# q and k parts kept in two 32-bit pieces instead of three bf16 ones, and attention products of 48 rows in halves of the TensorE array

### What does this kernel compute?

```
x = L0_attn_x                                  # (8, 1024, 256)
xn = (x - mean) / sqrt(var + 1e-5)
q, k, v = xn @ Wq.T, xn @ Wk.T, xn @ Wv.T      # 16 heads of 16
q, k = q*cos + rotate_half(q)*sin, k*cos + rotate_half(k)*sin
scores = einsum('bqhd,bkhd->bhqk', q, k) / 4
scores = where(later key, -inf, scores)
s = (softmax(scores) @ v) @ Wo.T
xr = xn / norm(xn) * sqrt(256) * norm_gamma    # input of the expert block
logits = einsum('bnd,esd->bnes', xr, slots_normed)
slots = einsum('bnd,bnes->besd', xr, softmax(logits, axis=n))
...
x = x + s * silu(expert block)
... (second layer, untouched)
```

### What was edited?

Projection. The RMS-normalised tokens are no longer made by VectorE with their gamma, nor turned. A factor per token, rho, is kept in SBUF; ScalarE makes the natural layout from it, the turned copy is that of the normal tokens, and dispatch applies rho as the scale of its logit copy and gamma in its slots (in a scalar_tensor_tensor that takes the place of a tensor_scalar). The rotation is split anew: GpSimd does one product with sin over 512 columns, VectorE the product with cos from PSUM and the sum. q and k are turned once in 32 bits (4 transposes in place of 12), and split after that into two parts of type float32r: ScalarE's copy is the high one, VectorE's difference the low one. v is stored without its padding, which GpSimd adds in the attention phase.

Attention. A head's product has 3 x 16 = 48 rows (51 with the maxima) of float32r. Heads of even number lie on partitions 0 to 63, those of odd number on 64 to 127, and their matmuls use only that half of the array's rows. A causal mask is two bf16 matmuls of 64 rows and 128 and 64 columns, in place of one of 128 rows. TensorE's order alternates one parity of a score unit with one maximum unit, and the maxima run 23 units ahead: of 40 units of a step, the first 23 are made two steps before the scores that use them. There are 4 buffers for the exponentials in place of 3, and q, k and v are loaded three steps ahead in place of two.

```diff
...
-        turn = ph.sb("turn", [P, 4, 4, P])
-        qk = ph.sb("qk", [P, 2, 2 * D])
+        turn = ph.sb("turn", [P, 4, 2, P])
+        qk_sw = ph.sb("qk_sw", [P, 2, 2 * D])
         ra = ph.sb("ra", [P, 2, 2 * D])
-        rb = ph.sb("rb", [P, 2 * D])
+        rb = ph.sb("rb", [P, 2, 2 * D])
         roped = ph.sb("roped", [P, 2, 2 * D])
-        rest = ph.sb("rest", [P, 2, 2 * D])
-        parts = ph.sb("parts", [P, 2, 3, 2 * D], BF16)
-        vp = ph.sb("vp", [P, 4, H, VP])
-        part_t = ph.sb("part_t", [P, 2, 2, 3, 2, QT * P], BF16)
+        vt = ph.sb("vt", [P, 4, D])
+        part_t = ph.sb("part_t", [P, 2, 2, 2, 2, QT * P], F32R)
         tr = [ph.ps(f"tr{u}", [P, 4, P]) for u in range(2)]
         pqk = [ph.ps(f"pqk{u}", [P, 2 * D]) for u in range(2)]
         pv = [ph.ps(f"pv{u}", [P, 512]) for u in range(2)]
-        tb = ph.ps("tb", [P, 2, 2, 4, P], BF16)
+        tb = [ph.ps(f"tb{u}", [P, 2, 2, P]) for u in range(2)]
...
+                sp.dma_start(v_c[b, :, :, i].rearrange("g p n -> p g n"),
+                             vt[:, u].rearrange("p (g n) -> p g n", g=G)).then_inc(stored[u].sem, 16)
...
+            def times_sin(t, b, i):
+                u = i % 2
                 gp.wait_ge(*qk_copied(t + 1))
-                gp.wait_ge(*rope_done(t))
-                table = lambda a, part, n: a[:, i:i + 1, part].broadcast_to((P, 2 * H, n))
-                gp.tensor_tensor(bh[:, :, lo], qs[:, :, hi], table(sin, lo, DH // 2), ALU.mult)
-                gp.tensor_tensor(bh[:, :, hi], qs[:, :, lo], table(sin, hi, DH // 2), ALU.mult).then_inc(sin_done.sem, 1)
-                gp.wait_ge(*sin_done(t + 1))
-                gp.wait_ge(*cos_done(t + 1))
-                gp.wait_ge(*rest_done(t - 1))
-                gp.wait_ge(*part0_done(t - 1))
-                gp.tensor_tensor(roped[:, u], ra[:, u], rb[:, :], ALU.add).then_inc(rope_done.sem, 1)
-
-            staggered(gp, ALL, [(5, rope), (1, roots)], R)
+                gp.wait_ge(*rope_done(t - 1))
+                gp.tensor_tensor(heads(rb[:, u]), heads(qk_sw[:, u]), sin[:, i:i + 1, :].broadcast_to((P, 2 * H, DH)),
+                                 ALU.mult).then_inc(sin_done.sem, 1)
+
+            staggered(gp, ALL, [(1, roots), (5, times_sin)], R)
...
+            def keep_hi(t, b, i):
+                ac.wait_ge(*parts_turned(t + 1))
+                ac.wait_ge(*parts_stored[i // QT](b))
+                ac.activation(part_t[:, i // QT, :, 0, :, (i % QT) * P:(i % QT + 1) * P], tb[i % 2][:, :, :, :],
+                              ACT.Copy).then_inc(hi_done.sem, 1)
 
             def copy_turned(t, b, i):
                 ac.wait_ge(*turned(t + 1))
                 ac.wait_ge(*stored[i % 4](quarter(b, i)))
                 ac.wait_ge(*projected(t - 3))
-                ac.activation(turn[:, i % 4], tr[i % 2][:, :, :], ACT.Copy).then_inc(turn_copied.sem, 1)
+                ac.activation(turn[:, i % 4], tr[i % 2][:, 0:2, :], ACT.Copy).then_inc(turn_copied.sem, 1)
+
+            def scale_rms(t, b, i):
+                ac.wait_ge(*rho_done(t + 1))
+                ac.wait_ge(*stored[i % 4](quarter(b, i)))
+                ac.activation(xrn[:, i % 4], xn[:, i % 2], ACT.Copy, scale=rho[:, bass.ds(t, 1)]).then_inc(xr_done.sem, 1)
 
             def copy_qkv(t, b, i):
                 u = i % 2
                 ac.wait_ge(*projected(t + 1))
-                ac.wait_ge(*rope_done(t - 1))
-                ac.activation(qk[:, u], pqk[u][:, :], ACT.Copy).then_inc(qk_copied.sem, 1)
+                ac.wait_ge(*sin_done(t - 1))
+                ac.activation(heads(qk_sw[:, u])[:, :, lo], heads(pqk[u][:, :])[:, :, hi], ACT.Copy)
+                ac.activation(heads(qk_sw[:, u])[:, :, hi], heads(pqk[u][:, :])[:, :, lo], ACT.Copy).then_inc(qk_copied.sem, 1)
                 ac.wait_ge(*stored[i % 4](quarter(b, i)))
-                ac.activation(vp[:, i % 4, :, 0:DH], pv[u][:, 0:D].rearrange("p (h d) -> p h d", d=DH),
-                              ACT.Copy).then_inc(v_copied.sem, 1)
-
-            def first_part(t, b, i):
-                ac.wait_ge(*rope_done(t + 1))
-                ac.wait_ge(*parts_turned(t - 1))
-                ac.activation(parts[:, i % 2, 0], roped[:, i % 2], ACT.Copy).then_inc(part0_done.sem, 1)
-
-            def copy_k(t, b, i):
-                ac.wait_ge(*parts_turned(t + 1))
-                ac.wait_ge(*parts_stored[i // QT](b))
-                ac.activation(part_t[:, i // QT, 1, :, :, (i % QT) * P:(i % QT + 1) * P].rearrange("p c e t -> p (c e) t"),
-                              tb[:, 1].rearrange("p a b t -> p (a b) t")[:, 0:6], ACT.Copy).then_inc(k_copied.sem, 1)
-
-            staggered(ac, ALL, [(6, middle_part), (3, copy_turned), (7, copy_k), (5, first_part), (4, copy_qkv)], R)
+                ac.activation(vt[:, i % 4], pv[u][:, 0:D], ACT.Copy).then_inc(v_copied.sem, 1)
+
+            staggered(ac, ALL, [(7, keep_hi), (3, copy_turned), (4, copy_qkv), (2, scale_rms)], R)
...
             def transpose(t, b, i):
                 pe.wait_ge(*xn_done(t + 1))
                 pe.wait_ge(*turn_copied(t - 1))
                 for c in range(2):
-                    pe.transpose(tr[i % 2][:, c], xn[:, i % 2, c * P:c * P + P], ident[:, :])
-                pe.wait_ge(*xr_done(t + 1))
-                for c in range(2):
-                    mm = pe.transpose(tr[i % 2][:, 2 + c], xrn[:, i % 4, c * P:c * P + P], ident[:, :])
+                    mm = pe.transpose(tr[i % 2][:, c], xn[:, i % 2, c * P:c * P + P], ident[:, :])
                 mm.then_inc(turned.sem, 1)
 
             def project(t, b, i):
                 u = i % 2
                 pe.wait_ge(*turn_copied(t + 1))
-                pe.wait_ge(*v_copied(t - 1))
+                pe.wait_ge(*cos_done(t - 1))
                 for c in range(2):
                     pe.matmul(pqk[u][:, :], turn[:, i % 4, c], w_t[:, c, 0:2 * D], start=c == 0, stop=c == 1)
+                pe.wait_ge(*v_copied(t - 1))
                 for c in range(2):
                     mm = pe.matmul(pv[u][:, 0:D], turn[:, i % 4, c], w_t[:, c, 2 * D:3 * D], start=c == 0, stop=c == 1)
                 mm.then_inc(projected.sem, 1)
 
             def turn_parts(t, b, i):
-                pe.wait_ge(*part2_done(t + 1))
-                pe.wait_ge(*q_copied(t))
-                pe.wait_ge(*k_copied(t))
+                u = i % 2
+                pe.wait_ge(*rope_done(t + 1))
+                pe.wait_ge(*lo_done(t - 1))
                 for qc in range(2):
-                    for c in range(3):
-                        for e in range(2):
-                            at = qc * D + e * P
-                            ce = c * 2 + e
-                            mm = pe.transpose(tb[:, qc, ce // 4, ce % 4], parts[:, i % 2, c, at:at + P], ident_bf[:, :])
+                    for e in range(2):
+                        at = qc * D + e * P
+                        mm = pe.transpose(tb[u][:, qc, e], roped[:, u, at:at + P], ident[:, :])
                 mm.then_inc(parts_turned.sem, 1)
 
             staggered(pe, ALL, [(7, turn_parts), (3, transpose), (4, project)], R)
...
                 u = i % 2
                 ve.wait_ge(*rs_done(t + 1))
                 ve.wait_ge(*turned(t - 1))
+                ve.wait_ge(*xr_done(t - 1))
                 ve.tensor_scalar(xn[:, u], xt[:, i % 4], mv[:, u, 0:1], rs[:, u, 0:1], ALU.subtract, ALU.mult) \
                     .then_inc(xn_done.sem, 1)
-                ve.wait_ge(*xr_done(t - 1))
-                ve.tensor_scalar(xs[:, u], xt[:, i % 4], mv[:, u, 0:1], rs[:, u, 1:2], ALU.subtract, ALU.mult) \
-                    .then_inc(xs_done.sem, 1)
-
-            def scale(t, b, i):
-                ve.wait_ge(*xs_done(t + 1))
-                ve.wait_ge(*stored[i % 4](quarter(b, i)))
-                ve.tensor_tensor(xrn[:, i % 4], xs[:, i % 2], gam[:, :], ALU.mult).then_inc(xr_done.sem, 1)
+
+                ve.scalar_tensor_tensor(out=rho[:, bass.ds(t, 1)], in0=rs[:, u, 1:2], scalar=v2[:, u, 0:1],
+                                        in1=rs[:, u, 0:1], op0=ALU.mult, op1=ALU.mult).then_inc(rho_done.sem, 1)
 
             def times_cos(t, b, i):
                 u = i % 2
                 ve.wait_ge(*qk_copied(t + 1))
                 ve.wait_ge(*rope_done(t - 1))
-                ve.tensor_tensor(heads(ra[:, u]), heads(qk[:, u]), cos[:, i:i + 1, :].broadcast_to((P, 2 * H, DH)), ALU.mult) \
+                ve.tensor_tensor(heads(ra[:, u]), heads(pqk[u][:, :]), cos[:, i:i + 1, :].broadcast_to((P, 2 * H, DH)), ALU.mult) \
                     .then_inc(cos_done.sem, 1)
 
-            def last_part(t, b, i):
-
-                u = i % 2
-                ve.wait_ge(*part1_done(t + 1))
+            def add_rope(t, b, i):
+                u = i % 2
+                ve.wait_ge(*cos_done(t + 1))
+                ve.wait_ge(*sin_done(t + 1))
                 ve.wait_ge(*parts_turned(t - 1))
```

(246 more changed lines are left out.)

162 lines of the change are left out of this document (79 added, 83 removed).

### Where does the old version spend its time?

One profiled execution on the slowest core, in us unless ns is written; L12 is line 12 of the kernel. 1 busy time (PEld: TensorE's weight loads), 2 busy tenths in 40 slices (PEclk: granted clock), 3 DMA queues, 4 the chain that ended last, 5 costly groups with the idle time before them and its releaser, 6 DMA issues. The chain is left out here.

```text
span 5191.5 us, 87908 instructions
## 1 busy us (share of the span) xinstructions
PE 4556.6 (88%) x26928; PEld 2907.7 (56%) x26928; DVE 3329.1 (64%) x6451; ACT 1800.2 (35%) x2980; POOL 1273.0 (25%) x928
## 2 busy tenths in 40 slices
PE   6666999999997888887998989997888888699998
PEld 3442333333333556556997877885444444377776
DVE  8996666666663553533443445665777777588887
ACT  4553555555554342424551114441000000033333
POOL 6772000000000131220000002222222222167776
PEclk9997999999998899988999999999999999899999
DMA  4554434343432222212225753443222222111111
GB/s 145 164 167 107 79 71 75 70 76 66 80 72 64 90 85 85 89 65 93 100 75 184 238 189 127 142 143 98 64 65 60 62 65 65 53 44 54 56 53 51
DMA packets 449097, 483.90 MB, mean 93 GB/s; under 512 B 59921, under 2 KB 360465, under 8 KB 447826
## 3 DMA queue, kind: packets, MB, share of 16 engines
q1 hardware_dynamic: 446674, 472.45, 32.3%
q0 software_dynamic: 2176, 8.39, 0.5%
HBM read 278.01 MB, written 201.88 MB: 92 GB/s over the span
## 5 line engine op out<-in xcount | busy, mean ns | idle before, releaser
L683 DVE TENSOR_REDUCE at_mx<-at_sm 128x1 f32<-128x512 f32 (+3 forms) x1216 | 735.7, 656 | 411.6 <-PE at_sm L576 299.7
L662 ACT ACTIVATE at_pt<-at_st 128x1024 f32<-128x1024 f32 (+2 forms) x640 | 585.1, 937 | 526.3 <-PE at_st L601 361.8
L572 PE MATMUL at_sm<-at_ks,at_qs 96*128 96x512 bf16 (+3 forms) x1536 | 462.7, 346 | 115.9 <-DVE at_mx L683 50.0
L597 PE MATMUL at_st<-at_qs,at_ks 99*128 99x512 bf16 (+3 forms) x1536 | 403.2, 335 | 3.7 <-DMA at_qs<-at_nmt 3.3
L1774 POOL TENSOR_TENSOR rt_qx<-rt_qkT,rt_hm 128x1024 f32<-128x1024 f32 x128 | 241.2, 1906 | 669.0 <-PE rt_p_a L1797 608.2
L572 PEld LDWEIGHTS at_sm<-at_ks,at_qs 96*128 96x128 bf16 x1536 | 151.3, 100 | 377.3 <-DVE at_mx L683 276.6
L1805 PE MATMUL rt_p_r<-rt_st,rt_qkT 128*128 (+3 forms) x640 | 277.2, 531 | 65.9 <-DVE rt_acc L1915 63.5
L1915 DVE SCALAR_TENSOR_TENSOR rt_acc<-rt_p_r,rt_gt,rt_acc 128x128 f32<-128x128 f32 x896 | 304.2, 348 | 24.9
L613 PE MATMUL at_o<-at_pt,at_vs 128*32 128x512 f32 (+3 forms) x3072 | 315.0, 497 | 0.1
L812 POOL MEMSET di_ones<- 128x128 f32 x1 | 0.2, 209 | 1207.2 <-POOLq L66 1207.2
L820 POOL TENSOR_TENSOR di_lg<-di_lg,di_mb 128x1024 f32<-128x1024 f32 x64 | 165.7, 2627 | 530.7 <-ACT di_mb L923 530.7
(11 more groups left out here) (234 smaller groups left out, 9528.7 us busy)
## 6 DMA issues: line engine op xcount, KB each, us to landing
s_ec_t<-di_ect SPq DMA_DIRECT2D x64, 512.0 KB, 2.6
mx_ect<-s_ec_t SPq DMA_DIRECT2D x64, 512.0 KB, 3.5
s_qk_parts<-pr_part_t SPq DMA_DIRECT2D x64, 384.0 KB, 3.8
at_qs<-s_qk_parts SPq DMA_DIRECT2D x192, 128.0 KB, 4.0
at_ks<-s_qk_parts SPq DMA_DIRECT2D x192, 128.0 KB, 6.2
s_v_pad<-pr_vp SPq DMA_DIRECT2D x64, 256.0 KB, 2.5
at_vs<-s_v_pad SPq DMA_DIRECT2D x32, 512.0 KB, 8.3
s_o_t<-at_ot SPq DMA_DIRECT2D x64, 256.0 KB, 2.1
```

Source lines behind the costliest of these rows:

```text
L572: mm = pe.matmul(bank[:, at:at + n], qs[u][0:ROWS, h, i * P:i * P + P], ks[u][0:ROWS, h, part * 512:part * 512 + n], start=True, stop=not ...
L597: mm = pe.matmul(tile[:, at:at + nq], ks[u][0:ROWS + NMAX, h, j * P:j * P + P], qs[u][0:ROWS + NMAX, h, q0:q0 + nq], start=True, stop=not ...
L662: ac.activation(pt[k % 3][:, h0:h0 + per, 0:nq], src, ACT.Exp, scale=DH ** -0.5) \
L683: ve.tensor_reduce(mx[:, part, i, h0:h0 + per], sm[m % 2][:, 0:per * n].rearrange("p (h n) -> p h n", h=per), AX.X, ALU.max).then_inc(sm_r ...
```

### How long did it take before?

| | |
|---|---|
| time, median of 3 | 5192.84 us |
| span of the profiled execution | 5191.5 us |
| busy share over the span | PE 88%, PEld 56%, DVE 64%, ACT 35%, POOL 25% |
| 200 to 300 us (projection phase), busy in 100 us | PE 70.42, PEld 44.29, DVE 95.70, ACT 51.71, POOL 73.17; granted clock 0.91; DMA share 0.54 |
| 900 to 1100 us (attention phase), busy in 200 us | PE 182.11, PEld 75.72, DVE 126.40, ACT 106.83, POOL 0.00; granted clock 0.96; DMA share 0.39 |
| 400 to 450 us | PE busy 17.08 of 50: the projection phase ends and the attention phase begins |
| 1700 to 1750 us | the dispatch phase has begun |

### What was expected?

The prediction took VectorE to bound the projection and TensorE the attention. From 5193 us it took 85 us for the projection and 210 us for the attention, giving 4898 us, with a range of 4790 to 5020.

### Faster or slower?

New time over old: 1.0445, so slower.

The changed kernel takes 5424.62 us (median of 4 runs, 5418.47 to 5436.72) against 5193.06 us; the ratio is 1.0445, with a 95% interval of 1.0428 to 1.0461. It is 4.5% slower, where 5.7% faster was forecast.

What follows compares the result with a forecast made beforehand.

Steps and rivals of the forecast that it cites:

- The projection: Projection phase: VectorE bounds it; with products removed a tile goes from 6.25 to 4.9 us, so 64 tiles save about 85 us.
- The halves overlap: Attention, TensorE: products in the two array halves overlap, a 512-column pair costing 0.24 us for 0.43, saving some 6.5 us over 48 pairs.
- The strongest way to the other side: Attention: halves don't overlap, mask and float32r products cost 8 us more per step, giving 5364 us; slower had chance 0.06.
- The step of 30.2 us: Attention: a step falls from 36.8 to 30.2 us through overlap and fewer waits, less mask costs; 32 steps save 210 us.
- The premise that float32r costs no more per column: Attention products: float32r priced no dearer per column, from 256 columns with their weight load at 0.13 us.
- The phases behind: Dispatch phase, after the attention: it keeps its time.

### Why was the prediction wrong?

**The main cause: TensorE's clock in the attention.** The forecast priced every matmul of the attention at the full clock, as the kernel before had it (0.97 from 500 to 1400 us). The changed kernel was granted 0.63 there, with TensorE busy 98% of the time. The new products use 48 or 51 rows of a half of the array, in float32r, and with these the clock stands at its lower level of 1.2 GHz for about half of a step to nearly all of it, and mostly falls there while TensorE is busy. That such products leave too little of the array in use is the reading that fits all runs; the quantity itself wasn't measured. The one step that had the full clock took 34.7 us; the mean of 30 steps was 46.2 us, against 36.8 before. That difference of 9.4 us in 32 steps is 301 of the 314 us that the attention lost. Against the forecast of 30.2 us a step, 16.0 us are missing: 11.5 of them lie between the step at full clock and the mean step, and 4.5 in the step at full clock itself (below).

That the clock follows rows is shown. With only the products' rows raised to 64 of a half (the added rows add nothing to the softmax, and columns, order, type and loads stay) the changed kernel took 5171.64 us in place of 5424.62, with the clock in the attention at 0.89 in place of 0.63 and the same 34.7 us for a step at full clock. With the old kernel's products cut from 96 rows to 32, in bf16 and the undivided array, its attention ran at a clock of 0.50 and the time rose from about 5191 to 6297.8 us: less work in each product, and a step went from 35.7 to 71.7 us. That it isn't rows alone is shown by bfloat16 in place of float32r at 48 rows: 5049.41 us at a clock of 0.87. Why the type matters is open: the matmuls then follow each other sooner, and no run changed their spacing alone. With both edits the clock was 0.96 and the time 5006.55 us.

The Trainium skill's page "TensorE: Matmul & The Clock Gate", section "What's actually happening", says that the default state is throttled "and activity releases the throttle". The kernel before agrees: between its projection and its attention TensorE was busy 17.08 us of 50 at a clock of 0.64, and 47.12 us of 50 at 1.00 from 500 us on. But the Trainium skill's account of the low level is idle time, and here the measurement decides: with TensorE 98 to 99% busy by the profile the clock stood at 0.63 and 0.50.

**The projection: right.** The step said that VectorE bounds this phase, that taking away its RMS and gamma products and a difference brings 6.25 us a tile to 4.9, and that 85 us are won. VectorE went from 95.70 to 64.48 us busy in 100, 42 tiles passed in 200 us (4.76 each), and the phase ended 98.2 us earlier. VectorE itself gained more than forecast: at that pace it needs 3.1 us a tile, not 4.6, and bounds the phase no longer. What sets 4.76 us wasn't looked into, so the close hit is in part luck.

**The halves overlap: right.** The strongest way to the other side was that they don't, with 5364 us. The time came near that, 5425, for another reason, and that nearness is chance. The timeline of the changed kernel in its step at full clock (start, length, engine and line):

```profile
1762.10 0.26 PE L549 MATMUL at_st<-at_causal_k,at_spread 64*128 64x64 bf16 x2
1762.14 0.50 PE L559 MATMUL at_sm<-at_ks,at_qs 48*128 48x512 f32 x1
1762.17 0.36 PE L583 MATMUL at_st<-at_qs,at_ks 51*128 51x256 f32 x1
```

A maxima product of 512 columns runs from 1762.14 to 1762.64, and a score product of the other half starts 0.03 us behind it and is done before it. In the kernel before, with the undivided array, the next matmul starts 0.215 us or more behind a product of 512 columns.

**The step of 30.2 us: mis-sized even at the full clock.** The forecast counted 6.5 us saved by overlap, 3 us given back by masks and most of 4 us of waits won. Steps without a loss of clock took 34.7 us against 35.7 before: 1 us was won where a mean step was to win 6.6. A count from the traces gives each matmul the time until the next one starts, less TensorE's idle time, in one step at full clock (us):

| | before | changed | changed, bfloat16, 48 rows |
|---|---|---|---|
| 48 products of 512 columns | 12.3 | 8.4 | 7.6 |
| 48 products of 384 columns or fewer | 5.5 | 7.5 | 4.6 |
| masks (64 before, 128 after) | 5.9 | 7.8 | 7.3 |
| values, and the turn of the maxima | 9.7 | 9.7 | 9.7 |
| TensorE idle | 2.3 | 1.3 | 2.3 |
| step | 35.7 | 34.7 | 31.5 |

The overlap saved 1.9 us in place of 6.5. A pair of products of 512 columns went from 0.51 to 0.35 us, where 0.43 to 0.24 was forecast, and the narrower products became dearer. (The forecast had read 0.32 to 0.37 us for a single product; its 0.43 for a pair follows from no row.) Masks gave back 1.9 us and waits won 1.0.

The premise that float32r costs no more per column came from a full-array product of 256 columns in another phase (0.13 us each), and was carried to narrow products in halves, with a weight load for each that was put at 0.12 us. In bfloat16, at full clock, the same step takes 31.5 us, so float32r is 3.2 us of the 4.5 missing (102 us in 32 steps), and 2.9 of the 3.2 lie in the products of 384 columns or fewer; the other lines of the table nearly cancel. Float32r's weight load takes 184 ns against 93, and its product of 128 columns 310 ns against 220. On this the Trainium skill's page "TensorE: Matmul & The Clock Gate", section "Weight-path perf modes — Fast Weight Load (FWL) and DoubleRow", says that the fast weight load is not used for FP32 input. The two durations agree with that, if the rule covers float32r, which its sentence doesn't name.

**The phases behind: nearly as said.** They took 15.9 us more, where no change was forecast. The other runs with the changed projection and dispatch show 12 to 15 us of it too, and the run built from the old kernel none (3538.8 us). About 5 us lie in dispatch; why the rest appears in phases whose code is the same stays open.

What also stays open: how much of the clock's loss a different order of the same products could have avoided. No run changed the order or the lead of 23 units alone. Nor did a run part the rows in use from the values that they hold.

### What carries over to other kernels?

When a change packs narrower matmuls, or fewer rows, into a phase that TensorE bounds, price it at both clock levels and look at which level the new mix of matmuls will be granted; a busy share near 100% is no sign that the clock is high. In a profile, read TensorE's busy time together with its granted clock: 194.70 us of 200 at a clock of 0.62 is less work done than 182.11 at 0.96. Where rows of a half are free, filling them with zeros in one operand costs nothing at full clock (34.7 us a step with 48 or 64 rows) and may buy clock back; and a narrow product's weight load has to be priced in the type and shape that it will have.

### What did the runs show of the hardware?

TensorE's granted clock fell while it was busy (at 23 of 30 falls in the changed kernel's attention), and it fell with the rows in use: 0.97 with 96 rows, 0.50 with 32, in products of the same columns and type. After a wait of 3 to 4 us the clock came back within about 10 us with 96 rows, and after 55 us with 48 rows of a half in float32r. Rows that hold zeros in one operand and ones in the other count as rows in use (0.63 to 0.89 with 48 to 64 rows of a half). With two thirds of the rows taken away a step took 71.7 us against 35.7, and the phase 2322 us against 1221.

The number of rows had no effect on the duration of a matmul or a weight load at full clock: 489 ns with 48 rows and 487 ns with 64 for 512 columns, 184 ns for both weight loads. The two rows with 48:

```profile
L559 PE MATMUL at_sm<-at_ks,at_qs 48*128 48x512 f32 x24 | 11.5, 489 | 0.2
...
L559 PEld LDWEIGHTS at_sm<-at_ks,at_qs 48*128 48x128 f32 x49 | 8.7, 184 | 2.5 <-DVE at_mx L671 2.1
```

Float32r's cost in halves of the array depends on the width of the product: 48 products of 512 columns took 8.4 us of TensorE's time in a step against 7.6 in bfloat16, and 48 of 384 columns or fewer took 7.5 against 4.6.
